# Local attention: the first query copies on ScalarE, a normalisation on VectorE, the places of the maxima, and a feed-forward block ahead of the last weighted sum

### What is the reference?

```
x = x + LN(L0_attn(LN(x)));  x = x + LN(ffn0(LN(x)))
x = x + LN(L1_attn(LN(x)));  x = x + LN(ffn1(LN(x)))

def L1_attn(x):                      # 16 heads of 8 features
    q, k, v = split(x @ Wqkv.T + bqkv)
    scores = q . k[n - offset] * scale + pos_bias   # -inf where n - offset < 0
    out = softmax(scores over offsets) . v[n - offset]
    return (out * sigmoid(x @ Wgate.T + bgate)) @ Wout.T + bout

def ffn(x):
    h = silu(x @ w1.T * s1) * (x @ w2.T * s2)
    h = gelu(h @ h1.T * s);  h = gelu(h @ h2.T * s)
    return h @ w3.T * s3
```

### What does the change do?

- The query copies of turns 0 and 1 into `q_apart` are made by four ScalarE copies each instead of four DMAs; the first stands behind the last feed-forward product, the second behind the remaining early projections.
- The normalised input of the local attention's second chunk (`POOL_XN`, entry FF0, 1) is made by VectorE (`apply_x`) instead of GpSimd.
- The projections of group 3 of the first chunk move ahead in the order; the maxima of turn 3 start later and are packed closer; placing and settling move later by 0.05 (turn 1 keeps its own place).
- The first "up" block of the second feed-forward layer stands ahead of the last weighted sum; its ring buffers move to other memory.

```diff
@@ -181,7 +181,7 @@
         rden = [place(f"rden{c}", 20 * K + 2 * NF * 32 + (2 + c) * P, P) for c in range(NC)]
         kxt = place("kxt", 21 * K, NF, P)
 
-        hid_at, ring_at = ((8 * K, 15 * K), (0, 4 * K)), ((12 * K, 13 * K, 14 * K), (12 * K, 13 * K, 14 * K))
+        hid_at, ring_at = ((8 * K, 15 * K), (0, 4 * K)), ((12 * K, 13 * K, 14 * K), (21 * K, 22 * K, 14 * K))
         hid_hi = [[place(f"hid_hi{i}{b}", at, NB, CH, dt=F32R) for b, at in enumerate(hid_at[i])] for i in range(2)]
         hid_lo = [[place(f"hid_lo{i}{b}", at + 2 * K, NB, CH, dt=F32R) for b, at in enumerate(hid_at[i])] for i in range(2)]
         gated, full, gelu = ([place(f"{s}{i}", ring_at[i][k], 2, CH) for i in range(2)]
@@ -242,6 +242,7 @@
         proj_mm, upper_ready, cat_ready = sem("proj_mm"), sem("upper_ready"), sem("cat_ready")
         v_mm, v_ready, gate_mm, gate_ready = (sem(s) for s in ("v_mm", "v_ready", "gate_mm", "gate_ready"))
         k_cleared, q_cleared, v_fixed, gaps_set = (sem(s) for s in ("k_cleared", "q_cleared", "v_fixed", "gaps_set"))
+        q_apart_set = sem("q_apart_set")
         q_apart_in = [sem(f"q_apart_in{k}") for k in range(2)]
         k_apart_in = [sem(f"k_apart_in{k}") for k in range(4)]
         tops_mm, top_taken, negtop_ready, negtop_spread, negtop_mm, negtop_placed, place_in = (sem(s) for s in (
@@ -289,7 +290,7 @@
 
         TAIL = 5
         POOL_Z = ((WA, 0),)
-        POOL_XN = ((FF0, 1), (WA, 0))
+        POOL_XN = ((WA, 0),)
 
         FAST_TAILS = ((LA, 0), (FF1, 1))
 
@@ -833,7 +834,7 @@
 
             def at(time, *step):
                 timed.append((time, len(timed), step))
-            for c, g, time in ((0, 2, -0.5), (0, 3, 0.0), (1, 0, 0.46), (1, 1, 0.66), (1, 2, 1.0), (1, 3, 1.2)):
+            for c, g, time in ((0, 2, -0.5), (0, 3, -0.12), (1, 0, 0.46), (1, 1, 0.66), (1, 2, 1.0), (1, 3, 1.2)):
                 at(time, "cat", c, KEY, g)
                 at(time + 0.08, "cat", c, QUERY, g)
             for c, time in ((0, -0.4), (1, 1.3)):
@@ -845,15 +846,16 @@
                 at((0.03, 0.05, 0.13, 0.19, 0.24)[k], "tail", FF0, 1, k)
             at(0.38, "turn", WA, 1)
             for n in range(len(TURNS)):
-                r, begin = n // 2, 0.44 * n - 1.02
-                at(max(begin - 0.3, -1.1 + 0.01 * n, 0.56 if n == 4 else -2), "part", QUERY, n)
+                r, begin = n // 2, 0.44 * n - (0.92 if n == 3 else 1.02)
+                if n >= 2:
+                    at(max(begin - 0.3, -1.1 + 0.01 * n, 0.56 if n == 4 else -2), "part", QUERY, n)
                 at(max(r - 0.96, -0.7) + 0.01 * n, "part", KEY, n)
                 for u in range(QBANKS):
-                    at(begin + 0.4 * u / QBANKS, "top", n, u)
+                    at(begin + (0.32 if n == 3 else 0.4) * u / QBANKS, "top", n, u)
                 at(begin + 0.41, "negate", n)
                 at(begin + 0.42, "spread", n)
-                at(0.1 if n == 1 else begin + 0.52, "place", n)
-                at(0.115 if n == 1 else begin + 0.6, "settle", n)
+                at(0.1 if n == 1 else begin + 0.57, "place", n)
+                at(0.115 if n == 1 else begin + 0.65, "settle", n)
             for n in range(len(ROUNDS)):
                 for k, (u, p) in enumerate((u + b, 2 * h + p) for u in range(0, U, 2) for h in range(2) for b in range(2) for p in range(2)):
                     at(n + k / 16, "prob", n, u, p)
@@ -874,21 +876,26 @@
 
             merged = []
             for step in FF_STEPS:
-                merged += [("ff", i) + step, *others.get(step, ())]
+                if ("ff", i) + step not in order:
+                    merged.append(("ff", i) + step)
+                merged += others.get(step, ())
             return merged
 
 
-        order = [("turn", FF0, 0), ("tail", LA, 1, 0)] + feed_forward(0, {
+        order = [("turn", FF0, 0), ("tail", LA, 1, 0)]
+        order += feed_forward(0, {
             (UP, 0, 3): [("tail", LA, 1, 1)], (HIDDEN, 0, 1, 1): [("tail", LA, 1, 2)],
             (HIDDEN, 0, 1, 3): [("tail", LA, 1, 3), ("tail", LA, 1, 4)], (HIDDEN, 0, 2, 2): [("turn", FF0, 1)],
             (UP, 1, 3): [("tail", FF0, 0, 0)], (HIDDEN, 1, 1, 1): [("tail", FF0, 0, 2)],
             (HIDDEN, 1, 1, 3): [("tail", FF0, 0, 3), ("tail", FF0, 0, 4), ("clear", 0)], (HIDDEN, 1, 2, 1): [("turn", WA, 0)],
             **{(HIDDEN, 1, 2, o + 2): [cat] for o, cat in enumerate(EARLY_CATS[:2])},
-            (OUT, 1): EARLY_CATS[2:] + [("clear", 1)]})
+            (OUT, 1): [("part", QUERY, 0)] + EARLY_CATS[2:] + [("part", QUERY, 1), ("clear", 1)]})
 
         last = len(ROUNDS) - 1
         order += attention_order()
         assert order.pop() == ("back", last)
+        first_up = ("ff", 1, UP, 0, 0)
+        order.insert(order.index(("weigh", last, U - 1)), first_up)
         order += feed_forward(1, {
             (UP, 0, 0): [("back", last)], (UP, 0, 3): [("flat_turn", 1)],
             (SUM, 0, 1, 1): [("project_out", 1)], (HIDDEN, 0, 1, 0): [("tail", WA, 1, 0)],
@@ -969,19 +976,17 @@
 
         def wa_sp(sp, step):
             what = step[0]
-            if what == "part" and step[1] == QUERY:
+            if what == "part" and step[1] == QUERY and step[2] >= 2:
 
                 n = step[2]
                 c, g = TURNS[n]
                 sp.wait_ge(cat_ready, CAT_AT["cat", c, QUERY, g] + 1)
-                sp.wait_ge(q_cleared, n % 2 + 1)
-                if n >= 2:
-                    sp.wait_ge(tops_mm, QBANKS * (n - 1))
+                sp.wait_ge(tops_mm, QBANKS * (n - 1))
                 for i in range(GH):
                     head = slice(ROWS * i, ROWS * (i + 1))
                     sp.dma_start(f32(q_apart[n % 2][head, :, QB * i:QB * (i + 1)]),
                                  f32(qcat[head, g, span(c)]).rearrange("p (m r) -> p m r", r=QB)).then_inc(q_apart_in[n % 2], 16)
-            elif what == "part":
+            elif what == "part" and step[1] == KEY:
 
                 n = step[2]
                 c, g = TURNS[n]
@@ -1071,8 +1076,10 @@
                 _, n, u = step
                 c, g = TURNS[n]
                 k = TOP_AT[step]
-                if u == 0:
-                    pe.wait_ge(q_apart_in[n % 2], GH * 16 * (n // 2 + 1))
+                if u == 0 and n < 2:
+                    pe.wait_ge(q_apart_set, GH * (n + 1))
+                elif u == 0:
+                    pe.wait_ge(q_apart_in[n % 2], GH * 16 * (n // 2))
                 if k >= 3:
                     pe.wait_ge(top_taken, 2 * (k - 2))
                 else:
@@ -1173,6 +1180,15 @@
                     act.wait_ge(cat_ready, n - 1)
                 nc.scalar.activation(upper[:, n % 2, :], ps[:, ring_bank(step), :], ACT.Identity,
                                      bias=bqk_low[:, which, g:g + 1], scale=low[:, which:which + 1]).then_inc(upper_ready, 1)
+            elif what == "part" and step[1] == QUERY and step[2] < 2:
+                n = step[2]
+                c, g = TURNS[n]
+                act.wait_ge(cat_ready, CAT_AT["cat", c, QUERY, g] + 1)
+                act.wait_ge(q_cleared, n + 1)
+                for i in range(GH):
+                    head = slice(ROWS * i, ROWS * (i + 1))
+                    nc.scalar.copy(q_apart[n][head, :, QB * i:QB * (i + 1)],
+                                   f32(qcat[head, g, span(c)]).rearrange("p (m r) -> p m r", r=QB)).then_inc(q_apart_set, 1)
             elif what == "gate":
                 _, c = step
                 act.wait_ge(gate_mm, c + 1)
```

### What did one profiled run look like?

How to read it: one execution, slowest core, us unless ns; L and a number is a source line. 1 busy time by engine, 2 the same in 40 slices (tenths; PEclk the granted TensorE clock), 3 DMA queues, 4 the chain that set the end, 5 groups by cost and what they waited for, 6 DMA issues and landing times.

```text
span 342.9 us, 5252 instructions; the slowest of 8 cores (336.9 to 342.9 us)
## 1 busy us (share of the span) xinstructions
PE 289.1 (84%) x1892; PEld 230.0 (67%) x1892; DVE 206.9 (60%) x705; ACT 157.9 (46%) x250; POOL 80.3 (23%) x78
## 2 busy tenths in 40 slices
PE   0599998989569999887885899989878888989991
PEld 0289986669447678675774677878656656757881
DVE  0812020387979858848689368687666635585854
ACT  2245435430037678550442248533434557657860
POOL 1294700051140201340122502403234500020101
PEclk9999999999969999997688589999988999999997
DMA  6689900000000000014102113621990000000011
GB/s 176 177 236 259 218 17 2 3 0 2 2 0 0 1 2 0 0 17 92 31 16 56 38 32 62 137 44 31 204 219 2 0 2 0 2 1 1 2 31 31
DMA packets 41042, 18.39 MB, mean 54 GB/s; under 512 B 28868, under 2 KB 37944, under 8 KB 41016
## 3 DMA queue, kind: packets, MB, share of 16 engines
q1 hardware_dynamic: 36520, 10.90, 15.3%
q0 software_dynamic: 4208, 6.51, 7.1%
q10 hardware_dynamic: 288, 0.65, 0.6%
HBM read 12.88 MB, written 0.58 MB: 39 GB/s over the span
## 4 chain that ended last, share of the span: by engine, by line
PE 49%; DVE 25%; issue 9%; POOL 7%; ACT 5%; DMA 3%; SPq 1%; POOLq 0%; DVEq 0%; ACTq 0%
PE ps L1134 5%; DVE ps L1242 4%; PE ps L439 4%; PE ps L91 4%; PE ps L92 3%; PE ps L93 3%; DVE stats L261 3%; PE ps L1108 3%; PE ps L702 3%; POOL spread L1029 3%; PE ps L703 3%; PE ps L1115 3%; POOL rstd L280 2%; DMA x<-in_x 2%; PE ps L1083 2%
## 5 line engine op out<-in xcount | busy, mean ns | idle before, releaser
L280 POOL TENSOR_TENSOR rstd<-rstd,minus_half 128x4 f32<-128x4 f32 x18 | 19.0, 1054 | 150.5 <-DVE rstd L267 150.5
L702 PE MATMUL ps<-hid_hi,h 128*128 128x512 f32 x128 | 51.2, 400 | 0.5 <-DVE hid_lo L789 0.3
L1242 DVE CUSTOM_DVE_ANT_0 ps<-ps,bias_q 128x224 f32<-128x224 f32 (+6 forms) x128 | 43.9, 396 | 12.4 <-PE ps L1083 11.9
L703 PE MATMUL ps<-hid_lo,h 128*128 128x512 f32 x128 | 50.6, 395 | 0.0
L1192 ACT ACTIVATE prob<-ps 128x512 f32<-128x512 f32 (+2 forms) x46 | 24.8, 541 | 34.5 <-PE ps L1115 34.1
L1083 PE MATMUL ps<-kcat,q_apart 128*128 128x224 f32 (+6 forms) x128 | 28.1, 317 | 7.4 <-DMA q_apart<-qcat 6.9
L1115 PEld LDWEIGHTS ps<-qcat,k_apart 128*128 128x128 f32 x152 | 26.7, 205 | 7.3 <-issue 2.0
L1083 PEld LDWEIGHTS ps<-kcat,q_apart 128*128 128x128 f32 x128 | 22.7, 218 | 12.1 <-DMA q_apart<-qcat 8.1
L764 ACT ACTIVATE hid_hi<-ps,ff_scale 128x512 fp32r<-128x512 f32 x32 | 22.4, 698 | 16.6 <-PE ps L703 16.6
L702 PEld LDWEIGHTS ps<-hid_hi,h 128*128 128x128 f32 x128 | 24.2, 189 | 7.4 <-DVE hid_lo L789 1.1
L789 DVE TENSOR_TENSOR hid_lo<-gelu,hid_hi 128x512 fp32r<-128x512 f32 x32 | 21.5, 688 | 12.2 <-ACT gelu L768 12.2
(11 more groups left out here) (164 smaller groups left out, 654.1 us busy)
## 6 DMA issues: line engine op xcount, KB each, us to landing
h<-in_L_h1t POOLq DMA_DIRECT2D x2, 1024.0 KB, 12.4
h<-in_L_h2t POOLq DMA_DIRECT2D x2, 1024.0 KB, 12.8
q_apart<-qcat SPq DMA_DIRECT2D x32, 64.0 KB, 2.3
k_apart<-kcat SPq DMA_DIRECT2D x16, 88.0 KB, 4.3
bias_k_lo_raw<-bias_by_distance SPq DMA_DIRECT2D x2, 512.0 KB, 16.2
k_apart<-kcat SPq DMA_DIRECT2D x16, 64.0 KB, 2.0
wk_raw<-in_L_WK ACTq DMA_DIRECT2D x1, 512.0 KB, 7.2
x<-in_x SPq DMA_DIRECT2D x2, 256.0 KB, 8.0
```

What stands on the lines that cost most here:

```text
L280: nc.gpsimd.tensor_tensor(rstd[:, cols], rstd[:, cols], minus_half[:, :], ALU.pow).then_inc(rstd_ready, 1)
L702: pe.matmul(ps[:, bank, :], w[:, k, o * P:(o + 1) * P], hid_hi[i][src][:, k, :], start=(k == 0), stop=False)
L703: return pe.matmul(ps[:, bank, :], w[:, k, o * P:(o + 1) * P], hid_lo[i][src][:, k, :], start=False, stop=(k == NB - 1))
L1242: nc.vector.tensor_tensor_reduce(out=o, in0=o, in1=backwards(bias_q[:, g, 0:cols]), scale=1.0, scalar=-FAR, op0=ALU.add, op1=ALU.max, accu ...
```

### What were the times without the change?

| what | before |
| --- | --- |
| median of 3 runs (lowest to highest) | 344.6 us (343.96 to 345.07) |
| the profiled execution: time, span of its slowest core | 344.66 us, 342.9 us |
| busy: PE / DVE / ACT / POOL | 289.1 / 206.9 / 157.9 / 80.3 us |
| 155 to 165 us: PE, DVE busy of 10 us; granted clock | 7.52, 7.63; 0.65 |
| 175 to 185 us: the same | 8.14, 9.24; 0.83 |
| 185 to 195 us: the same | 6.55, 4.63; 0.52 |
| 245 to 255 us: the same | 7.86, 7.79; 0.93 |
| 280 to 290 us, chain: ACT L753 (Silu) 285.37, DVE full 286.09, 287.56, PE L692 288.27 | start times |

### What happened to the run time?

About level: a run takes 0.45% less time than it did.

| | before | after |
| --- | --- | --- |
| median of 19 runs (lowest to highest) | 344.23 us (342.78 to 347.57) | 343.04 us (339.98 to 352.5) |
| ratio after / before, 95% interval | | 0.9955 (0.9935 to 0.9974) |
| profiled execution: span of the slowest core | 342.9 us (core 3) | 341.8 us (core 6) |
| cores that end over 243 us behind their first row of the bias scaling | 5 of 8 (244.0 to 244.6) | 2 of 8 (243.6, 243.9) |
| the other cores | 240.5 to 241.2 | 239.0 to 240.7 |

The change makes the kernel 0.45% faster, some 1.5 us, which is less than half of the forecast 3.6 us.

The account below looks back on a forecast made before the run. The local attention was taken as bound by hand-overs between TensorE, VectorE and GpSimd, no engine full; gains of 0.5 + 0.7 + 1.7 + 0.7 + 1.1 = 4.7 us, 3.6 us kept, gave 341.0 us, between 337.8 and 344.2.

Parts of the forecast that it names:

- five gains: Savings predicted in the local attention and at its end: 0.5, 0.7, 1.7, 0.7 and 1.1 us, summed to 4.7 us.
- Four of the gains: Those predicted inside the local attention: 0.5 us, 0.7 us, 1.7 us and 0.7 us.
- a case with a small chance: Strongest way to slower: later placing and settling, VectorE stalling in the normalisation; some 5 us slip, 346.5 us; slower had 0.11.
- The start: Attention start: ScalarE's copies let TensorE begin some 2.5 us sooner, but VectorE's unfinished work leaves about 0.5 us.
- The place of the first turn: Turn 0's place moves behind one more pair of products, where TensorE had idled 1.03 us for the spread; 0.7 us.
- The normalisation: VectorE takes 1.14 us against GpSimd's 3.13 us, so spread, placing and second-chunk transposes come about 1.7 us sooner.
- The query DMA of turn 3: Group 3's cats move ahead of the tail, so its query DMA lands sooner; estimated 0.7 us.
- The end: After the last exponentials, Silu table load and Silu run beside the weighted sum; first block 2.6 us sooner, about 1.1 us kept.

### Why was the prediction wrong?

The forecast was 341.0 us, from five gains that were added up to 4.7 us and cut to 3.6 us; the kernel gained 1.5 us. Four of the gains lie in the attention, and the step that failed is the adding: it let what the attention gains early run on to the end. The same forecast named what stops it, the settling of the last turn (VectorE adds the negated maxima, placed by TensorE, to the last group's queries) that comes to stand behind the output projection's place in the order, but only as a case with a small chance, and not as a term of the sum. The four gains were also sized too high: 3.6 us together, of which 1.4 us were there just ahead of that settling.

**Main cause.** The change moves placing and settling later by 0.05 in every turn but the second. For the last turn this puts VectorE's settling behind a late-biased score, whose products TensorE makes only behind a weighted sum of 3.19 us. On the slowest core VectorE stands idle for 3.80 us, and the settling runs at 257.66 though its input was ready at 252.91. The first chunk's output projection, which uses the bank that the settling reads, waits 1.47 us for it, with the layer tail and the next layer's input behind it. It starts at 258.49 us, where the kernel before had it at 258.44 us, although the weighted sum ahead of it had started 2.3 us sooner. The wait of 1.47 us stands on all eight cores, and on none of the kernel before. With that one settling put back ahead of the score, and all else as changed, the wait is gone on all eight and the kernel took 341.04 us, ratio 0.988 (0.9834 to 0.9926) to the kernel before, while the change as it is has 343.04 us and 0.9955 (0.9935 to 0.9974).

**What the wait is worth.** Up to the projection it is 1.6 us, read on two cores of the same course (5.65 us from the weighted sum's start to the projection, 4.02 us with the settling put back) and again on the cores that had a granted clock of 1.00 there (4.01 and 2.38 us). Some of that is given back behind it. With the settling put back, six of eight cores took 23.0 to 23.4 us from the projection to the last weighted sum, where the changed kernel's took 21.9 to 22.9 us, and at the last weighted sum the mean of the cores is 1.1 us sooner. Over all executions the mean span of a core is 0.9 us shorter with the settling put back (interval 0.2 to 1.6 us). The time, that of the slowest core, gained 2.0 us by the medians, and the cores with a mean granted clock of at most 0.936 went from 24 of 128 to 3 of 48; why there are fewer is not shown. That the kernel with the settling put back lands on the forecast 341.0 us is in part luck, since its mean core gained 2.5 us and not 3.6 us.

The late settling added alone to the kernel before left the time at 0.9997 (0.9965 to 1.0029). The wait of 1.47 us is there on all eight cores, but from the projection to the last weighted sum all eight took less than before (21.85 to 22.85 us against 22.93 to 23.13 us). What is left of the wait is 0.7 us at the last weighted sum by the mean of the cores, and 0.5 us (-0.1 to 1.2) in the mean span over all executions, too little for the slowest core's time to show.

**The start, 0.5 us.** Right in kind: TensorE's first products come 2.6 us sooner with ScalarE's copies (0.62 us each) than with the DMAs, but VectorE's first maximum only 0.5 us on the slowest core, 0.3 us by the median of the cores.

**The place of the first turn, 0.7 us.** Too much. TensorE's idle for the spread fell from 1.03 to 0.66 us, and by the median the second turn's spread starts 0.6 us later than before.

**The normalisation, 1.7 us.** Right as far as the spread: with VectorE's 1.14 us in place of GpSimd's 3.13 us, the spread behind it starts 1.8 us sooner by the median of the cores. No run takes this part back alone. The ratio of the two is 2.7; the Trainium skill, "Trainium Architecture — The Big Picture", section "The five engines, in one table", calls GpSimd about 2 times slower than VectorE in streaming elementwise work, and this case's trace shows more than that.

**The query DMA of turn 3, 0.7 us.** The wait is gone: ahead of that turn's first products TensorE stood idle for 3.34 us on the slowest core before, until a query DMA landed, and no core after has such a wait there. But the same change starts that turn's maxima later, and its spread starts 0.7 us later by the median of the cores, so that the 0.7 us reached the path is not shown.

**The four together, 3.6 us.** Too high. In one execution of each, the first weighted sum of the attention starts 2.1 us sooner by the median of the cores, but five of eight cores of the kernel before had a granted clock of 0.59 to 0.62 in the 10 us ahead of it. Over three executions with the old course and three with the new one the mean gain is 1.0 us there, and 1.4 us at the weighted sum ahead of the projection.

**The end, 1.1 us.** Right: 1.0 us, in every trace with the block moved, from the start of the last weighted sum to the second gated product (6.01 us before, 4.99 us after). Against the last weighted sum the first gated product comes 2.6 us sooner and most of that is not kept, since the second block's products still follow the sum and the transposes. The table load that now runs beside the sum takes 1.28 us; the Trainium skill, "ScalarE: Activation LUTs", section "What ACT_TABLE_LOAD costs", gives about 1283 ns, and the trace agrees.

For a core, then, the 1.0 us of the up block is most of what the change leaves. The up block alone, on the kernel before, made the mean core 1.0 us shorter (0.2 to 1.7), and the change without it 0.2 us (-0.5 to 0.8), against 1.6 us for the whole change. The slowest core has one more reason: cores with a mean granted clock of at most 0.936 were 79 of 200 before and 24 of 128 after. With the up block taken out of the change alone the time had the ratio 0.9961 (0.9928 to 0.9994), though its mean core kept nothing clear of noise.

### What carries over to other kernels?

When a step is moved in a list that every engine walks in order, look on each engine for what it has now come to stand behind; a step that is ready may wait there for another engine's long step, as this settling did for 4.75 us. Follow an early gain to the next point where two paths meet, and price that point before the gains are added up. Where the slowest of eight cores is the metric, compare cores of the same course, since medians over all cores hide the group that sets the time; and count a gain over the cores of several executions, since one execution gave 2.1 us here where three gave 1.0 us.

### What did the runs show of the hardware?

Cores of one execution, which all run the same program, fall into groups with another granted clock. In the kernel before, the five cores with a mean granted clock of 0.934 to 0.935 ended 244.0 to 244.6 us behind their bias scaling, the three with 0.944 to 0.949 at 240.5 to 241.2 us. After the change the two cores with 0.935 and 0.936 ended at 243.6 and 243.9 us, the six with 0.944 to 0.945 at 239.0 to 240.7 us. These 3 us between the groups are twice what the whole change brought. Four ScalarE copies of 32 x 512 elements took 2.55 us together, no less each (0.62 us) than a copy of 128 x 512 out of TensorE's result banks (0.58 us). A wait of TensorE need not reach the end at its full length: with the late settling added alone, the stretch behind its wait of 1.47 us, up to the last weighted sum, took 21.85 to 22.85 us on the eight cores, and 22.93 to 23.13 us in the kernel before. In a part of it TensorE was granted 1.00 on one core with the wait, and 0.66 on one without.
